# Two expert layers of a hybrid block: roundings of steps 1 and 2 on ScalarE, a row loaded by halves, and a residual sum on VectorE

## Chip, core and metric

One core of one Trainium2 chip. The time is device microseconds of one execution of the whole program, the median over runs. The profile is one further execution, with every instruction's start and duration.

## What is computed

A block of four layers on 1024 tokens of 256 features, in float32, each as `x = x + layer(norm(x))`: a state-space layer with 32 heads, a mixture of experts, a second state-space layer with 64 heads, and the same mixture of experts again. Only the two expert layers are touched:

```
aff     = sigmoid(x @ wa)                      # 16 routed experts
topk_p, topk_i = top_k(aff, 2);  topk_p /= sum(topk_p)
combine = sum(one_hot(topk_i, 16) * topk_p)    # [token, expert]
expert(x) = w2( gelu(x @ g + gb) * (x @ w1 + b1) ) + b2
out     = x + sum of 2 shared experts(x) + sum over 16 experts of combine * expert(x)
```

## The kernel before

Features lie on the partitions for the first products of an expert and tokens on them for the second. Every float32 operand of a large product is split into a rounded part and a remainder, and a product is three matmuls: rounded with rounded, remainder with rounded, rounded with remainder.

An expert layer (`experts(n)`, n = 0 or 1, one such function in the program of each engine) is 36 steps: 18 experts, the two shared ones first, times two halves of 512 tokens. Steps 0 to 3 are the shared experts. A step s passes through these stations:

- TensorE, `up(s)`: 12 matmuls of 128x512 (L722), the gate and the factor, into one of two wide regions of the PSUM. `up(s)` waits until hidden(s - 2) has read the region it writes.
- ScalarE, `gelu(s)` (L1439).
- GpSimd, from step 4 on: the gate times the expert's row of `combine`, which lies broadcast over all partitions in one of four row buffers (L2407, counted by `gated`).
- VectorE, `hidden(s)`: the factor plus its bias, times the gate (L1894, counted by `hid`).
- VectorE, `split_hidden(s)`: the rounded part (L1905, `hid_hi`) and the remainder (L1907, `hid_lo`), into one of two slots of `split_hid`.
- TensorE, `down(s)`: 12 matmuls of 128x256 (L960) that add the expert's output into the PSUM. It waits for `hid_lo` and for the weights' remainder (`down_lo`).

TensorE's order is written out by hand: up(0), up(1), up(2), down(0), up(3), down(1), the transpose of the routing matrix (L975, waits for the router's last result and for hidden(2)), down(2), up(4), and from then on up(s), down(s - 2). The other engines run their own lists and meet TensorE only in the semaphores.

Beside the steps, VectorE computes the router, in two halves: `route_first` behind step 0 (up to L1941) and `route_second` behind step 1 (from L1920 to L1954, some ten small instructions). Every second step ScalarE rounds the weights of the next expert (L1192 twice, L1427) and GpSimd takes their remainders (L2200 twice, L2391); L1427 waits for the `down` that last read its slot. ScalarE copies the transposed routing matrix (L1452) in step 4; the DMA queue of SP stores it to `scratch_e`, waits, and loads it back as broadcast rows of 512 KB, and three times as a narrow matrix for the output biases. The same queue loads the experts' weights. In step 8 GpSimd adds the norm's result v to x (L2411), which the last sums of the layer wait for (`res`). In the first layer GpSimd also prepares constants for the next layer in steps 9, 13 and 17 (`fixed`, L2424, L2429, L2433). In steps 7 and 9 ScalarE, and in steps 10 and 12 VectorE, split the routing matrix for the biases (`share_hi`, `share_lo`, L1460, L1980).

## Time and profile before

| | |
|---|---|
| median of 3 runs | 1076.72 us (1075.82 to 1077.52) |
| the profiled execution | 1076.35 us |
| its span, first to last instruction | 1075.0 us |
| mean granted clock of TensorE | 0.993 |

The span is what the trace covers; 1.35 us of the profiled execution lie around it. In a row of the timeline the first number is the start in us from the span's beginning, the second the duration (of the whole run of like instructions where "xN" is above 1), then engine, line of the kernel, operation, output and inputs with shapes, and in brackets how long the engine sat idle ahead of it and what ended that. PE is TensorE, DVE VectorE, ACT ScalarE, POOL GpSimd, SPq the DMA queue of SP. The ends of matmuls are modelled.

### The profile page before, as it was taken

The page shows a single profiled execution, that of the slowest core. Times are in us where ns is not written, and L with a number is a line of the kernel's source. Part 1 is how long each engine was busy: PE and PEld are TensorE (multiplying, and loading weights), DVE is VectorE, ACT ScalarE, POOL GpSimd, SP SyncE. Part 2 cuts the span into 40 slices and gives each one's busy share as a digit, 9 for nine tenths or more (in the row PEclk, how much of TensorE's full clock was granted, in tenths as well). Part 3 has the DMA queues.
Part 4 walks back from the last instruction along what each step waited for, and adds up shares of the span by engine and source line. Part 5 has one row for each costly group of instructions (what it writes and reads, how often), then busy time and mean ns, then how long its engine had stood idle before and what let it go on. Part 6 is the DMA issues. An engine that isn't in the chain of part 4 may idle for free.

```text
span 1075.0 us, 23860 instructions
## 1 busy us (share of the span) xinstructions
PE 1027.3 (96%) x9886; PEld 852.1 (79%) x9886; DVE 794.6 (74%) x1191; ACT 615.5 (57%) x954; POOL 699.0 (65%) x685
## 2 busy tenths in 40 slices
PE   7899999999999999999999999999899889999998
PEld 6688888888888888888887888888664577788887
DVE  4689888898888888788876785556849864786454
ACT  5888787776867778777645232223883543432221
POOL 4886786886868868688683488654377223295553
PEclk9899999999999999999999999999999999999999
DMA  3312111121121211111020463302031120253411
GB/s 112 112 71 79 50 60 70 41 80 51 60 69 40 80 52 66 63 40 51 2 70 4 117 231 103 122 32 82 36 91 26 30 71 2 78 175 108 118 55 40
DMA packets 47388, 76.28 MB, mean 71 GB/s; under 512 B 11366, under 2 KB 34258, under 8 KB 47282
## 3 DMA queue, kind: packets, MB, share of 16 engines
q1 hardware_dynamic: 47282, 74.77, 21.9%
q8 instruction: 78, 1.28, 0.5%
q14 instruction: 28, 0.23, 0.1%
HBM read 68.46 MB, written 2.36 MB: 66 GB/s over the span
## 4 chain that ended last, share of the span: by engine, by line
PE 63%; DVE 20%; POOL 8%; ACT 4%; issue 3%; SPq 1%; DMA 1%; DVEq 0%; POOLq 0%; ACTq 0%
PE psum L722 33%; PE psum L960 7%; DVE arena L1742 7%; PE psum L694 4%; PE psum L810 4%; PE psum L802 3%; PE psum L855 3%; DVE arena L1779 2%; PE psum L1074 2%; PE psum L1038 1%; SPq L520 1%; PE psum L1108 1%; DVE v L2048 1%; DVE arena L1798 1%; DVE arena L1806 1%
## 5 line engine op out<-in xcount | busy, mean ns | idle before, releaser
L722 PE MATMUL psum<-vT,split 128*128 128x512 f32 x2136 | 538.5, 402 | 8.1 <-DVE arena L1742 5.5
L722 PEld LDWEIGHTS psum<-vT,split 128*128 128x128 f32 x2136 | 390.8, 189 | 97.1 <-DVE arena L1742 7.0
L1742 DVE SCALAR_TENSOR_TENSOR arena<-psum,arena 128x1023 f32<-128x1023 f32 (+2 forms) x208 | 265.7, 1277 | 76.1 <-ACT arena L1267 52.8
L2200 POOL TENSOR_TENSOR split<-arena,split 128x256 fp32r<-128x256 f32 x178 | 134.7, 770 | 63.5 <-ACT split L1192 63.3
L1267 ACT ACTIVATE arena<-psum,arena 128x512 f32<-128x512 f32 x160 | 109.1, 690 | 73.8 <-PE psum L722 72.9
L2407 POOL TENSOR_TENSOR arena<-arena,bcast 128x512 f32<-128x512 f32 x64 | 85.1, 1332 | 93.1 <-ACT arena L1439 82.0
L1439 ACT ACTIVATE arena<-psum,arena 128x512 f32<-128x512 f32 x72 | 49.5, 687 | 164.1 <-PE psum L722 163.1
L1894 DVE SCALAR_TENSOR_TENSOR arena<-psum,arena 128x512 f32<-128x512 f32 x72 | 53.9, 748 | 101.1 <-POOL arena L2407 100.7
L960 PEld LDWEIGHTS psum<-split_down,split_hid 128*128 128x128 f32 x864 | 112.6, 191 | 9.5 <-DVE split_hid L1907 3.7
L960 PE MATMUL psum<-split_down,split_hid 128*128 128x256 f32 x864 | 115.2, 283 | 3.0 <-DVE split_hid L1907 3.0
L2227 POOL TENSOR_TENSOR arena<-arena,v 128x1021 f32<-128x1021 f32 x32 | 76.5, 2390 | 44.6 <-DVE arena L1742 44.4
L1284 ACT ACTIVATE arena<-arena 128x1024 f32<-128x1024 f32 x80 | 84.4, 1058 | 31.4 <-POOL arena L2227 19.8
L694 PE MATMUL psum<-ident,arena 128*128 128x128 f32 x568 | 73.0, 274 | 8.3 <-POOL arena L2257 4.8
L694 PEld LDWEIGHTS psum<-ident,arena 128*128 128x128 f32 x568 | 64.1, 141 | 20.0 <-POOL arena L2257 8.5
L1192 ACT CAST split<-arena 128x256 fp32r<-128x256 f32 x178 | 67.4, 401 | 6.8 <-DMA arena<-in_wd 6.8
L1907 DVE TENSOR_TENSOR split_hid<-arena,split_hid 128x512 fp32r<-128x512 f32 x72 | 67.8, 942 | 2.5
L802 PEld LDWEIGHTS psum<-arena 128*128 128x128 f32 x512 | 61.2, 192 | 2.0
L802 PE MATMUL psum<-arena 128*128 128x128 f32 x512 | 62.5, 275 | 0.0
L810 PE MATMUL psum<-arena 128*64 128x64 f32 x1792 | 61.2, 223 | 0.7 <-POOL arena L2235 0.7
L810 PEld LDWEIGHTS psum<-arena 128*64 128x64 f32 x1792 | 56.3, 138 | 6.3 <-issue 5.1
L2218 POOL TENSOR_TENSOR bcast<-bcast,arena 128x1024 f32<-128x1024 f32 x32 | 60.8, 1900 | 0.0
L1905 DVE CAST split_hid<-arena 128x512 fp32r<-128x512 f32 x72 | 50.0, 695 | 7.9 <-PE psum L960 0.6
(228 smaller groups left out, 1514.8 us busy)
## 6 DMA issues: line engine op xcount, KB each, us to landing
bcast<-scratch_a SPq DMA_DIRECT2D x32, 512.0 KB, 3.7
bcast<-scratch_e SPq DMA_DIRECT2D x32, 512.0 KB, 4.2
arena<-in_w_a SPq DMA_DIRECT2D x16, 768.0 KB, 4.4
arena<-in_wg SPq DMA_DIRECT2D x36, 128.0 KB, 3.6
arena<-in_wu SPq DMA_DIRECT2D x36, 128.0 KB, 3.5
arena<-in_wd SPq DMA_DIRECT2D x36, 128.0 KB, 4.0
arena<-in_wout_a SPq DMA_DIRECT2D x8, 256.0 KB, 2.6
arena<-in_w_b SPq DMA_DIRECT2D x10, 128.0 KB, 4.7
```

The source lines that it names most:

```text
L694: m = pe.transpose(bank[:, i * P:(i + 1) * P], src, ident[:, :])
L722: m = pe.matmul(bank, split[:, t % SPLITS, i, q, :], vT[:, j, q, half * BANK:(half + 1) * BANK], start=(n == 0), stop=(n == 3 * KD - 1))
L802: m = pe.matmul(chunk(bank, i), chunk(cv_a[:, j % 2, 1 + g, :], c), chunk(cv_a[:, j % 2, 3 + g, :], c), start=True, stop=True)
L810: m = pe.matmul(out[half, :], lhs[:, half], rhs, start=True, stop=True)
L960: m = pe.matmul(out_cols(c), split_hid[:, s % 2, ih, (c % 4) * P:(c % 4 + 1) * P], split_down[:, p % DOWNS, iw], start=(p == 0 and c % 2 = ...
L1267: act.activation(tile[:, hs], wide_of(t)[:, hs], ACT.Identity, scale=w[:, TAPS - 1:TAPS], bias=0.0).then_inc(sem["tap0"], 1)
L1284: act.activation(tile, tile, ACT.Silu).then_inc(sem["silu"], 1)
L1742: dve.scalar_tensor_tensor(out=tile[:, s:T], in0=bank[:, 0:T - s], scalar=cw_a[:, j, i, TAPS - 1 - s:TAPS - s], in1=tile[:, s:T], op0=ALU. ...
L1907: dve.tensor_tensor(split_hid[:, s % 2, 1], hid_e[:, s % 2, :], split_hid[:, s % 2, 0].bitcast(F32), ALU.subtract).then_inc(sem["hid_lo"], 1)
L2200: pool.tensor_tensor(split[:, t % SPLITS, 1], raw, split[:, t % SPLITS, 0].bitcast(F32), ALU.subtract).then_inc(sem["split"], 1)
L2227: pool.tensor_tensor(tile, tile, term_of(j, i)[:, far:T], ALU.add).then_inc(sem["light"], 1)
L2407: pool.tensor_tensor(gate, gate, row_buf[b][:, half * BANK:(half + 1) * BANK], ALU.mult).then_inc(sem["gated"], 1)
```

## The change

- In each expert layer the rounded parts of steps 1 and 2 are made by ScalarE, both behind gelu(2). VectorE does hidden(1), hidden(2), the remainder of step 1, `route_second`, the remainder of step 2. All other steps keep their order.
- The first row of `combine` is loaded as two halves of 512 tokens, each with its own semaphore; GpSimd's step 4 waits for the first half. Row 1 is loaded in step 4 of the queue's list in place of step 3, behind the narrow matrices and the weights of an expert.
- x + v is taken from GpSimd's step 8 and done by VectorE in four parts of two token chunks each, behind `split_hidden` in steps 12 to 15, one count of `res` for each.

```diff
--- before.py
+++ after.py
@@ -334,6 +334,10 @@
 
 BIAS_OF = {14: (0, 1, 2, 3), 16: (4, 5, 6, 7)}
 BIAS_HI_AT, BIAS_LO_AT = 3, 5
+
+RESIDUAL_AT = (12, 13, 14, 15)
+
+ROUND_BESIDE = (1, 2)
 SHARE_HI_AT, SHARE_LO_AT = (7, 9), (10, 12)
 
 ROWS_OF_PARTS = (0, 32, 64)
@@ -522,6 +526,13 @@
             def load_row(row, src):
                 b = ROW_AT[row][0]
                 load(f"row{b}", row_buf[b], src.to_broadcast([P, T]))
+
+            def load_first_row(n):
+
+                b = ROW_AT["e", n, 0][0]
+                for half, name in enumerate(("first", f"row{b}")):
+                    ts = slice(half * BANK, (half + 1) * BANK)
+                    load(name, row_buf[b][:, ts], scratch_e[n][0:1, ts].to_broadcast([P, BANK]))
 
             def load_pair(j):
                 if j >= 2:
@@ -595,9 +606,11 @@
                         load("scr_e", scratch_e[n].rearrange("e (c t) -> (e c) t", c=NC),
                              G_["c2"])
                         on.wait_ge(sem["scr_e"], 16 * (n + 1))
+                        load_first_row(n)
+                        rows = 1
                     if n == 0 and LOADED_FROM <= s < LOADED_FROM + TILES_B + 2:
                         load_second_layer(s - LOADED_FROM)
-                    if s >= ROUTED_AT:
+                    if s > ROUTED_AT:
                         while rows < min(E, s // 2 + 1):
                             if rows >= 4:
                                 on.wait_ge(sem["gated"], n_routed(n, 2 * SH + 2 * (rows - 4) + 1))
@@ -1451,6 +1464,15 @@
                         on.wait_ge(sem["exp_step"], n + 1)
                         act.copy(G_["c2"], wide_of(COMB_TURN)[:, 0:P]).then_inc(sem["turned"], 1)
                     gelu(s)
+                    if s == ROUND_BESIDE[-1]:
+                        for p in ROUND_BESIDE:
+                            at = len(STEPS) * n + p
+                            if at >= 2:
+                                on.wait_ge(sem["down"], at - 1)
+                            else:
+                                on.wait_ge(sem["out_split"], 1)
+                            on.wait_ge(sem["hid"], at + 1)
+                            act.copy(split_hid[:, p % 2, 0], hid_e[:, p % 2, :]).then_inc(sem["hid_hi"], 1)
                     if s == BIAS_HI_AT:
                         on.wait_ge(sem["b2"], 48 * (n + 1))
                         act.copy(bias_e[0:ROWS, :], G_["b2"][0:ROWS, :]).then_inc(sem["bias_hi"], 1)
@@ -1903,7 +1925,10 @@
                         on.wait_ge(sem["out_split"], 1)
                     on.wait_ge(sem["hid"], at + 1)
                     dve.tensor_copy(split_hid[:, s % 2, 0], hid_e[:, s % 2, :]).then_inc(sem["hid_hi"], 1)
-                    on.wait_ge(sem["hid_hi"], at + 1)
+                    hidden_lo(s)
+
+                def hidden_lo(s):
+                    on.wait_ge(sem["hid_hi"], len(STEPS) * n + s + 1)
                     dve.tensor_tensor(split_hid[:, s % 2, 1], hid_e[:, s % 2, :], split_hid[:, s % 2, 0].bitcast(F32),
                                       ALU.subtract).then_inc(sem["hid_lo"], 1)
 
@@ -1963,11 +1988,19 @@
                         for q in range(2):
                             statistics(2, q, experts_done)
                     hidden(s)
-                    split_hidden(s)
-                    if s == 1:
+                    if s not in ROUND_BESIDE:
+                        split_hidden(s)
+                    if s == ROUND_BESIDE[-1]:
+                        hidden_lo(1)
                         route_second()
+                        hidden_lo(2)
                     if s == BIAS_AT and n == 0:
                         before_second_layer()
+                    if s in RESIDUAL_AT:
+                        q = RESIDUAL_AT.index(s)
+                        cs = slice(2 * q, 2 * q + 2)
+                        on.wait_ge(sem["ln_v"], NC * (2 * n + 2))
+                        dve.tensor_tensor(x[:, cs, :], x[:, cs, :], v[:, cs, :], ALU.add).then_inc(sem["res"], 1)
                     if s == BIAS_LO_AT:
                         rs = slice(ROWS_OF_PARTS[1], ROWS_OF_PARTS[1] + EXPERTS)
                         on.wait_ge(sem["bias_hi"], n + 1)
@@ -1989,7 +2022,7 @@
                     on.wait_ge(sem["pair"], n + 1)
                 else:
                     on.wait_ge(sem["down"], len(STEPS) * n + STEP_OF[EXPERTS - 1, q // 2] + 1)
-                on.wait_ge(sem["res"], n + 1)
+                on.wait_ge(sem["res"], NC // 2 * (n + 1))
                 dve.tensor_tensor(x[:, 2 * q:2 * q + 2, :],
                                   psum[:, 4 * BANK + 2 * q * D:4 * BANK + (2 * q + 2) * D].rearrange(
                                       "p (c d) -> p c d", c=2),
@@ -2403,12 +2436,12 @@
                         b, count = ROW_AT["e", n, i]
                         gate = gate_e[:, s % 3, :]
                         on.wait_ge(sem["gelu"], len(STEPS) * n + s + 1)
-                        on.wait_ge(sem[f"row{b}"], count)
+                        if i == 0 and half == 0:
+                            on.wait_ge(sem["first"], 16 * (n + 1))
+                        else:
+                            on.wait_ge(sem[f"row{b}"], count)
                         pool.tensor_tensor(gate, gate, row_buf[b][:, half * BANK:(half + 1) * BANK],
                                            ALU.mult).then_inc(sem["gated"], 1)
-                    if s == BIAS_AT:
-                        on.wait_ge(sem["ln_v"], NC * (2 * n + 2))
-                        pool.tensor_tensor(x[:, :, :], x[:, :, :], v[:, :, :], ALU.add).then_inc(sem["res"], 1)
                     if n == 0 and s in FIXED_AT:
                         fixed(FIXED_AT.index(s))
```

(A line that adds `first` to the list of semaphores is left out.)

## Rows read from the trace of the kernel before

**Rows 1.** The page, part 1: busy us, share of the span, instructions.

```profile
PE 1027.3 (96%) x9886; PEld 852.1 (79%) x9886; DVE 794.6 (74%) x1191; ACT 615.5 (57%) x954; POOL 699.0 (65%) x685
```

**Rows 2.** Busy time by stretch: length, engines (instructions), PE clock, DMA share, GB/s.

```profile
933.00:1067.00 134.00, 134.00 (x757) 116.46 (x756) 79.03 (x97) 37.05 (x76) 81.21 (x75) 1.00 0.34 106
```

**Rows 3.** Timeline of TensorE, first expert layer.

```profile
593.47 1.60 PE L960 MATMUL psum<-split_down,split_hid 128*128 128x256 f32 x12
594.91 2.96 PE L722 MATMUL psum<-vT,split 128*128 128x512 f32 x12
597.71 1.60 PE L960 MATMUL psum<-split_down,split_hid 128*128 128x256 f32 x12
599.57 0.30 PE L975 MATMUL psum<-ident,arena 128*128 128x128 f32 x1 [0.26 <-DVE arena L1894]
601.16 1.70 PE L960 MATMUL psum<-split_down,split_hid 128*128 128x256 f32 x12 [1.29 <-DVE split_hid L1907]
...
609.74 2.96 PE L722 MATMUL psum<-vT,split 128*128 128x512 f32 x12
```

**Rows 4.** Timeline of VectorE, first expert layer.

```profile
593.39 0.74 DVE L1894 SCALAR_TENSOR_TENSOR arena<-psum,arena 128x512 f32<-128x512 f32 x1
...
594.63 0.69 DVE L1907 TENSOR_TENSOR split_hid<-arena,split_hid 128x512 fp32r<-128x512 f32 x1
595.24 0.40 DVE L1920 TENSOR_REDUCE arena<-arena 128x8 f32<-128x128 f32 x1
...
597.54 0.29 DVE L1949 TENSOR_TENSOR arena<-arena 128x128 f32<-128x128 f32 x1
...
598.18 0.58 DVE L1954 TENSOR_TENSOR arena<-arena 128x128 f32<-128x128 f32 x1
...
599.98 1.12 DVE L1907 TENSOR_TENSOR split_hid<-arena,split_hid 128x512 fp32r<-128x512 f32 x1
...
607.43 0.75 DVE L1894 SCALAR_TENSOR_TENSOR arena<-psum,arena 128x512 f32<-128x512 f32 x1 [4.41 <-POOL arena L2407]
```

**Rows 5.** Timeline of GpSimd, first expert layer.

```profile
597.87 1.48 POOL L2200 TENSOR_TENSOR split<-arena,split 128x256 fp32r<-128x256 f32 x2 [4.55 <-ACT split L1192]
599.83 0.72 POOL L2391 TENSOR_TENSOR split_down<-arena,split_down 128x256 fp32r<-128x256 f32 x1 [0.48 <-ACT split_down L1427]
606.04 1.29 POOL L2407 TENSOR_TENSOR arena<-arena,bcast 128x512 f32<-128x512 f32 x1 [5.48 <-DMA bcast<-scratch_e]
```

**Rows 6.** Timeline of ScalarE, first expert layer.

```profile
596.51 0.69 ACT L1439 ACTIVATE arena<-psum,arena 128x512 f32<-128x512 f32 x1 [3.55 <-PE psum L722]
...
599.90 0.27 ACT L1452 COPY arena<-psum 128x128 f32<-128x128 f32 x1
...
616.16 0.61 ACT L1460 CAST split_gate<-arena 82x512 fp32r<-82x512 f32 x1
```

**Rows 7.** Timeline of TensorE around steps 12 and 16, first layer.

```profile
633.74 1.59 PE L960 MATMUL psum<-split_down,split_hid 128*128 128x256 f32 x12
635.46 3.06 PE L722 MATMUL psum<-vT,split 128*128 128x512 f32 x12
...
651.55 1.60 PE L960 MATMUL psum<-split_down,split_hid 128*128 128x256 f32 x12
653.24 3.07 PE L722 MATMUL psum<-vT,split 128*128 128x512 f32 x12
```

**Rows 8.** Timeline of GpSimd, steps 8 and 13 of the first layer.

```profile
622.59 4.63 POOL L2411 TENSOR_TENSOR x<-x,v 128x2048 f32<-128x2048 f32 x1
...
644.21 4.63 POOL L2424 TENSOR_SCALAR_AFFINE_SELECT arena<-arena 128x512 f32<-128x512 f32 x5
```

**Rows 9.** Timeline of TensorE, second expert layer.

```profile
931.56 1.70 PE L960 MATMUL psum<-split_down,split_hid 128*128 128x256 f32 x12 [1.29 <-DVE split_hid L1907]
```

**Rows 10.** DMA queue of SP, first layer; landing of the second layer's rows.

```profile
601.75 0.82 SPq L520 DMA_DIRECT2D bcast<-scratch_e  x2
...
DMA to landing us min/median/max: 3.6/4.0/7.9
```

More of the change, by code:

```diff
@@ L359 @@
  tap0 tap term light silu z decay decay_act expo expo_sel expd ud state square sq_sum nrm normed decay_pool nar_zero ln_bias
- turned pair bias_hi bias_lo share_hi share_lo gelu gated hid hid_hi hid_lo down down_hi down_lo ones_e router res x_out exp_step
+ turned pair first bias_hi bias_lo share_hi share_lo gelu gated hid hid_hi hid_lo down down_hi down_lo ones_e router res x_out exp_step
  bconst cw_half fixed pad piece masked masked_p y_zero gated_hi gated_lo wo_hi wo_lo out_split heads ud_b st_half tile_y y_out squared gates rms x_b x_a x_s out_lo x_lo sq_acc sq""".split()
```

## Prediction

> **What bounds the kernel now.** I read the page first: TensorE is busy 96% of the span, far above any other engine [rows 1]. A change on VectorE, ScalarE, GpSimd or in the queues can therefore only pay where TensorE stands still for one of them, so the next view was busy time by stage. From 933 us to 1067 us, nearly all of the second expert layer, TensorE is busy 134.00 of 134.00 us with a granted clock of 1.00, its 2.4 GHz level [rows 2]. What is left is the start of each expert layer and a few points of the first. The timeline of TensorE alone gives them.
>
> A step's second product normally hands over to the next step's first products after 1.44 us (593.47 to 594.91) [rows 3]. The second product of step 1 starts at 597.71 and would be through at 599.15; the router's transpose comes only at 599.57, and behind it the second product of step 2 only at 601.16, with 1.29 us of idle that ended with L1907, VectorE's remainder of step 2 [rows 3]. The second layer has the same wait, again 1.29 us, at 931.56 [rows 9]. Later in the first layer there are two more: 633.74 + 1.44 = 635.18 but the next product starts at 635.46 (0.28 us, step 12), and 651.55 + 1.44 = 652.99 against 653.24 (0.25 us, step 16) [rows 7]. I found no other stall of TensorE in either layer between the ramp and the last two steps, so this list is all the change can win: about 1.9 us in each ramp, and 0.53 us in the first layer.
>
> **Part 1, rounding by ScalarE.** Before, VectorE does in order: hidden 1 (593.39), rounding, remainder 1 (594.63 to 595.32), the router's second half (from 595.24; its last instruction, L1954, ends at 598.18 + 0.58 = 598.76), hidden 2, rounding, remainder 2 (599.98 + 1.12 = 601.10) [rows 4]. TensorE starts 0.06 us behind that. After the change, step by step:
>
> - Hidden 2 follows hidden 1 at once. Its gelu is out by 592.96, since ScalarE was idle for 3.55 us ahead of 596.51 [rows 6], and its products lie ahead of the second product that TensorE began at 593.47 [rows 3]. Hidden 1 is out at 594.13; hidden 2 runs from 594.05 to 594.80, as neighbouring instructions overlap by 0.08 (595.32 against 595.24 above).
> - ScalarE rounds step 1 from 594.17. The nearest row is its own cast of 512 columns, 0.61 us [rows 6], so it ends at 594.78. Step 2 must also wait for the second product of step 0 (593.47 + 1.60 = 595.07) and ends at 595.68. ScalarE's next work is the gelu at 596.51, which waits for TensorE; the two casts lie in that idle time and cost nothing. Were it gone, they would cost up to 1.2 us there.
> - Remainder 1: 594.81 to 595.50. The router's half starts at 595.42, 0.18 us later than before. Step 1's second product, at 597.71, does not notice.
> - The router's instructions now lie 0.18 us later against GpSimd, and here is the doubtful price. GpSimd runs two L2200 in 1.48 us from 597.87, 0.74 each [rows 5]. L1954 took 0.58 us in that time and ended 0.15 behind the end of the first (597.87 + 0.74 = 598.61); remainder 2 took 1.12 instead of 0.69 and ended 0.55 behind GpSimd's L2391 (599.83 + 0.72 = 600.55) [rows 4, 5]. I read this as taking turns: a VectorE instruction with two operands in SBUF waits until the GpSimd instruction in progress ends, and the other way round. L1949 moves to 597.72, still ahead of 597.87, and holds GpSimd off until 598.01; the two L2200 then end near 599.25 (an estimate: each needs 0.6 once it has its turn, and one small router instruction falls between). L1954 ends 0.15 later, at 599.40.
> - Remainder 2 follows from 599.32 and needs 0.69 us: 600.01. L2391 comes at 599.83 and finds it running. TensorE has done the transpose in between and starts at 600.07 in place of 601.16: a gain of 1.09, of which I take 1.05.
>
> Bounds: nothing, if L2391 or the L2200 get in ahead, for then remainder 2 again ends at 600.55 + 0.55 = 601.10; and 1.84, if no VectorE instruction waits (router out at 598.65, remainder at 599.26, TensorE at 599.32). I take the middle since the rows fix the order by 0.15 us. The second layer repeats the picture [rows 9], so twice: 2.10.
>
> The Trainium skill (SBUF — State Buffer, Who interferes with whom) states that a VectorE instruction with two SBUF inputs contends with a GpSimd instruction that reads SBUF, and that the second to issue is blocked until the first has finished. The 0.58 and 1.12 us agree; that issue order alone decides is why the bound of nothing gets a chance of its own below.
>
> **Part 2, the first row by halves.** The queue issues two transfers of half size where it had one row, sends row 1 behind three transfers of the combine matrix and three of weights, and so issues one transfer more. GpSimd waited 5.48 us for row 0, until 606.04 [rows 5], 4.29 us behind the issue at 601.75 [rows 10]. But nobody on TensorE waits there: hidden 4 is out at 607.43 + 0.75 = 608.18, and step 6 starts at 609.74 [rows 3, 4]. With TensorE 1.05 earlier it needs hidden 4 by 608.69, still 0.5 us to spare with the row as late as before. The scratch store hardly moves: the copy L1452 stands at 599.90, and ScalarE does another cast ahead of it that waits for TensorE. So part 2 is worth nothing, and the slack is what covers it. Row 1 is needed by GpSimd in step 6, behind weight work, with more than 2 us in hand; the added issue delays later weights by about 0.4 us, which GpSimd's relief below covers.
>
> **Part 3, x + v by VectorE.** L2411 holds GpSimd for 4.63 us from 622.59 [rows 8]; every product of GpSimd behind it, and through hidden 10 the 0.28 us stall at 635.46, is its work. Without it hidden 10 is out some 4 us earlier, and the stall goes: 0.28. It matters twice, because an earlier TensorE would otherwise run into the same late hidden 10 and give its first-layer 1.05 back. The second layer had no such stall: nothing there. The four new additions are 128x512 with both operands in SBUF; the nearest rows are L1907's 0.69 alone and 1.12 in GpSimd's way [rows 4]. They stand in steps 12 to 15, where VectorE normally waits for GpSimd, so VectorE hides them. What they cost is GpSimd's time: in step 13 five selects take 4.63 us [rows 8], and hidden 14 behind them already makes step 16 0.25 late. One addition falls there, but work that now meets the selects (a remainder of the shares) has moved out ahead of them. I take 0, between a gain of 0.25 and a loss of 1.4 (two additions of 0.69).
>
> **Sum.** 2 x 1.05 + 0.28 + 0 = 2.4 us. The profiled execution took 1076.35, so 1073.95; the median of the runs shown is 0.37 higher, so **1074.3**, 0.22% faster.
>
> **Rivals.**
>
> - *GpSimd gets in first.* L1949 is only 0.15 us ahead of L2200. If it loses, L1954 ends near 599.9, L2391 slips in, and remainder 2 ends at 601.1 as before. For: that is just what happened before. In both layers: only 0.28 is left, 1076.4 (chance 0.14). In one: 1075.4 (0.10).
> - *Less waiting than I think.* If the shared access costs nothing at the new times, 1.84 twice plus 0.28 and a little of step 16: 1073.0 to 1073.4 (0.12). Against: L1954 would meet an L2200 at nearly any time.
> - *The additions lock GpSimd out* in step 13, and step 16 starts 1.4 later: 1075.7 (0.08).
> - *Slower: half a row that comes late.* Part 2 makes two transfers of one. If the first half landed later than 4.85 us after its issue, hidden 4 would miss 608.69 and step 6 would stall one for one, in both layers. At 6.05 us the whole gain is gone; beyond 7.1 us the kernel is measurably slower; at the 7.9 us which the slowest row took [rows 10] the stall is 3.0 per layer, and 1074.3 + 6.0 = 1080.3. For: rows in flight have taken that long. Against: it is the first transfer in an empty queue, and the whole row needed 4.29. Chance 0.08, with whatever else could make it slower.
>
> The Trainium skill (DMA: Bandwidth & Descriptors, Rules for kernel authors) advises large transfers over many small ones, which speaks against the halves. No run here shows half a row yet.
>
> **Chances.** The forecast itself, 1073.8 to 1074.8, has 0.48. About 0.2% (2.15 us) is what a measurement of this kernel can tell from no change; that line is 1074.57, inside the forecast's own range. I give three quarters of it to the far side: 0.36 + 0.12 = 0.48 faster; 0.12 + 0.14 + 0.10 + 0.08 = 0.44 the same; 0.08 slower. The range, 1073.2 to 1076.5, takes in all but the slower case and the edge of the fastest.
>
> **What the profile would show.** Right: two ScalarE casts near 594.2 and 595.1; hidden 2 directly behind hidden 1; the second product of step 2 near 600.1 with idle of about 0.5 ahead of it; no gap at step 12; GpSimd's first product near 605; L2411 gone and four additions between 638 and 660. Wrong: remainder 2 with over 1 us or starting after 599.8; a TensorE idle ended by hidden 4 at step 6; a gap at step 16 of over 0.6 us. The prediction falls if TensorE's start of step 2's second product moves by less than 0.5 us, or if the gain is given back at steps 6, 12 or 16.

## The result, and the profile after

The changed kernel took 1075.20 us (median of 22 runs, 1072.33 to 1079.78) against 1077.87 for the kernel before (22 runs, 1074.69 to 1080.30). The ratio is 0.9979, with a 95% interval from 0.9970 to 0.9989: faster by 0.21%, just past what a measurement of this kernel can tell from no change. The forecast was 1074.3, faster by 0.22%. The size agrees, but the way to it does not: the ramps (the start of each expert layer) gave what was forecast, a new stall at step 6 took part of it back, and part of the measured gain does not lie in the expert layers at all. Both medians lie about 1 us above the numbers of the forecast, which started from three runs of the kernel before (1076.72).

The profiled execution of the changed kernel took 1074.34 us, its span 1073.0. In the listings L735 is the first product (L722 before), L973 the second (L960), L988 the router's transpose (L975), L1916 a hidden tile (L1894), L1932 a remainder (L1907), L1475 the new casts, L1975 and L1979 two of the router's last instructions (L1950, L1954), L2233 and L2424 GpSimd's remainders of weights (L2200, L2391), L2003 the new additions, L2443 GpSimd's product with a row (L2407).

First TensorE's timeline in the first expert layer, the answer to [rows 3] (start, length, engine, line, operation, and in brackets the idle time ahead and what ended it):

```profile
595.34 1.60 PE L973 MATMUL psum<-split_down,split_hid 128*128 128x256 f32 x12
597.19 0.33 PE L988 MATMUL psum<-ident,arena 128*128 128x128 f32 x1 [0.25 <-DVE arena L1979]
597.79 1.70 PE L973 MATMUL psum<-split_down,split_hid 128*128 128x256 f32 x12 [0.27 <-DVE split_hid L1932]
599.33 5.76 PE L735 MATMUL psum<-vT,split 128*128 128x512 f32 x24
604.94 1.60 PE L973 MATMUL psum<-split_down,split_hid 128*128 128x256 f32 x12
607.42 3.06 PE L735 MATMUL psum<-vT,split 128*128 128x512 f32 x12 [0.89 <-DVE arena L1916]
```

The 1.29 us of idle ahead of step 2's second product is 0.27. Below it is a stall that before did not have: step 6 starts 0.89 us late, behind hidden 4. Times from the start of a span can't be compared between two executions here, because the stage ahead ran at another clock. By stretch, of the changed kernel, then of the one before (length, then PE, its weight loads, VectorE, ScalarE, GpSimd; the last three columns are the granted clock, the DMA share and GB/s):

```profile
0.00:50.00 50.00, 40.48 (x202) 31.40 (x203) 28.96 (x45) 34.21 (x56) 31.48 (x53) 1.00 0.38 121
760.00:850.00 90.00, 80.30 (x1233) 48.40 (x1234) 70.83 (x93) 54.59 (x90) 54.14 (x34) 0.94 0.17 42
```

```profile
0.00:50.00 50.00, 40.96 (x180) 31.65 (x181) 28.96 (x45) 32.54 (x52) 29.35 (x52) 0.93 0.32 103
760.00:850.00 90.00, 79.36 (x1191) 47.15 (x1189) 71.03 (x95) 55.74 (x91) 55.41 (x35) 0.98 0.17 41
```

The granted clock of 0.93 against 1.00 stands in the first 50 us, where nothing was changed. So I measure each expert layer from its own first product of step 1, which starts at 587.77 and 918.17 before and at 585.40 and 916.66 after. Lengths in us, read from TensorE's timeline, for every kernel that was run (the runs are explained in the next section; "ramp" ends where step 2's second product starts; "step 6" is from there to the first product of step 6, 8.58 when nothing stands still; "9-12" and "12-16" go from the first product of the one step to that of the other, 12.72 and 17.43 when nothing stands still; "sum" goes from the first product of step 1 to that of step 18):

```
                        first layer                                      second layer
                        ramp   step 6  9-12   12-16  sum    store        ramp   sum    both
before                  13.39   8.58   13.00  17.78  74.52  1.56 whole   13.39  73.79  148.31
changed                 12.39   9.63   12.72  17.48  74.09  3.39 split   12.38  72.79  146.88
e1 changed again        12.40   9.08   12.72  17.64  73.71  3.35 split   12.40  72.80  146.51
e11 changed again       12.40  10.13   12.72  17.78  74.91  3.66 split   12.37  72.77  147.68
e2 part 1               12.37   8.58   13.08  17.76  73.57  1.56 whole   12.39  72.80  146.37
e3 parts 1, 3           12.40   9.83   12.72  17.66  74.50  3.53 split   12.40  72.81  147.31
e4 parts 1, 2           12.38   8.99   14.76  17.77  75.78  3.19 split   12.36  72.77  148.55
e8 part 3               13.39  10.11   12.72  17.93  75.92  1.57 whole   13.39  73.78  149.70
e5 fetch moved          12.36   8.57   12.72  17.58  73.01  1.56 whole   12.37  72.77  145.78
e6 copy first           11.59   9.19   12.72  17.78  73.15  3.16 split   11.57  71.98  145.13
e10 copy first again    11.57   9.66   12.72  17.76  73.58  3.44 split   11.59  72.00  145.58
e9 copy first, fill     11.41   9.47   12.72  17.78  73.26  2.46 split   11.58  72.05  145.31
e12 copy first, wide    11.58   8.58   12.72  17.46  72.12  1.57 whole   11.62  72.32  144.44
e7 before, copy first   12.68   8.63   13.45  17.78  74.42  1.56 whole   12.68  73.08  147.50
```

The column "store" is the time from SP's issue of the scratch store, through which the routed rows travel, to the issue of the row that waits for it; "split" says that the store's packets came in two parts, shown below. The gain in both layers is 148.31 - 146.88 = 1.43 us, and 1.80 and 0.63 in two more profiled executions of the same kernel: the ramps bring 2.01 of it and steps 9 to 16 of the first layer 0.58, step 6 takes 1.05 back and small shifts 0.1.

**The ramp.** VectorE's timeline, the answer to [rows 4], and ScalarE's and GpSimd's [rows 5, 6]:

```profile
591.02 1.40 DVE L1916 SCALAR_TENSOR_TENSOR arena<-psum,arena 128x512 f32<-128x512 f32 x2
592.44 0.69 DVE L1932 TENSOR_TENSOR split_hid<-arena,split_hid 128x512 fp32r<-128x512 f32 x1
593.05 0.42 DVE L1945 TENSOR_REDUCE arena<-arena 128x8 f32<-128x128 f32 x1
...
595.41 0.29 DVE L1974 TENSOR_TENSOR arena<-arena 128x128 f32<-128x128 f32 x1
595.62 0.70 DVE L1975 TENSOR_TENSOR arena<-arena 128x8 f32<-128x8 f32 x1
596.35 0.20 DVE L1977 RECIPROCAL arena<-arena 128x8 f32<-128x8 f32 x1
596.59 0.55 DVE L1979 TENSOR_TENSOR arena<-arena 128x128 f32<-128x128 f32 x1
597.06 0.68 DVE L1932 TENSOR_TENSOR split_hid<-arena,split_hid 128x512 fp32r<-128x512 f32 x1
```

```profile
591.79 0.62 ACT L1475 CAST split_hid<-arena 128x512 fp32r<-128x512 f32 x1 [1.20 <-DVE arena L1916]
592.74 0.62 ACT L1475 CAST split_hid<-arena 128x512 fp32r<-128x512 f32 x1 [0.33 <-PE psum L973]
```

```profile
595.50 1.49 POOL L2233 TENSOR_TENSOR split<-arena,split 128x256 fp32r<-128x256 f32 x2 [4.56 <-ACT split L1205]
597.46 0.87 POOL L2424 TENSOR_TENSOR split_down<-arena,split_down 128x256 fp32r<-128x256 f32 x1 [0.47 <-ACT split_down L1440]
605.21 1.30 POOL L2443 TENSOR_TENSOR arena<-arena,bcast 128x512 f32<-128x512 f32 x1 [6.88 <-DMA bcast<-scratch_e]
```

Both hidden tiles follow each other, the two casts lie in ScalarE's idle time, and the router starts behind the first remainder. VectorE and GpSimd still wait for each other: L1975, on a tile of 8 columns, takes 0.70 us and ends at 596.32, just behind the end of GpSimd's first L2233 (595.50 + 0.74 = 596.24). Where GpSimd came later, as in e6 below, the same instruction took 0.16. The second remainder runs alone in 0.68, and now it is GpSimd's L2424 that waits (0.87 where L2391 took 0.72). The Trainium skill (SBUF — State Buffer, Who interferes with whom) says that issue order decides who blocks, and that the other waits for the whole instruction; L1975's 0.70 and the remainder's 0.68 agree.

**Step 6.** SP's queue, the answer to [rows 10], and then the DMA packets from the store's issue to the row's issue (the window 597.85 to 601.25 in 40 cells of 0.085 us; first tenths of the 16 engines, then GB/s):

```profile
597.85 0.36 SPq L524 DMA_DIRECT2D scratch_e<-arena  x1
601.24 0.82 SPq L524 DMA_DIRECT2D bcast<-scratch_e  x2
```

```profile
GB/s 0 0 0 0 0 0 0 0 0 6 349 283 217 61 0 0 0 0 0 0 0 0 0 0 0 6 6 12 6 12 6 0 0 0 0 0 0 0 0 0
DMA packets 145, 0.08 MB, mean 24 GB/s; under 512 B 16, under 2 KB 144, under 8 KB 144
q8 instruction: 1, 0.02, 2.3%
```

The store moves in five cells, from 598.62 to 599.04, and then a few packets trickle behind, one or two in a cell, from 599.98 to 600.48. 6 GB/s over 0.085 us is one packet of 512 bytes, so the six cells hold eight; the store's 144 packets are 128 of 512 bytes and 16 small ones, eight and one for each of 16 engines. One engine's share is late. In the same window stands one packet of queue q8, code: 2.3% of 16 x 3.4 us is 1.25 us on one engine. A finer cut of the window has it start at 598.74 to 598.78, so it ends near 600.01, which is where the trickle begins. Over the execution q8 moves 1.28 MB in 78 packets; over TensorE's 9886 products and 9886 weight loads that is 65 bytes each, so I take it for TensorE's program. Its pace fits: from 400 to 500 us TensorE runs 944 products and q8 moves 7 packets, from 600 to 700 us 557 and 4, from 800 to 900 us 2376 and 19.

### The profile page after: what moved, and what is told of

Its sections match the earlier page's. It is cut to its first block, busy times and chain, and to the rows that moved or that the text cites. A ratio compares the mean times of both kernels' runs of the same rounds, so it can differ in the third digit from the quotient of the medians.

```text
span 1073.0 us, 23864 instructions
## 1 busy us (share of the span) xinstructions
PE 1025.8 (96%) x9886; PEld 851.0 (79%) x9886; DVE 791.0 (74%) x1195; ACT 618.0 (58%) x958; POOL 687.5 (64%) x683
## 3 DMA queue, kind: packets, MB, share of 16 engines
q8 instruction: 78, 1.28, 0.5%
HBM read 68.46 MB, written 2.36 MB: 66 GB/s over the span
## 4 chain that ended last, share of the span: by engine, by line
PE 67%; DVE 20%; POOL 5%; ACT 4%; issue 3%; DMA 1%; SPq 0%; DVEq 0%; POOLq 0%; ACTq 0%
PE psum L735 35%; PE psum L973 8%; DVE arena L1764 6%; PE psum L707 4%; PE psum L823 4%; PE psum L815 4%; PE psum L868 3%; DVE arena L1801 2%; PE psum L1087 2%; PE psum L1051 1%; PE psum L1121 1%; DVE arena L1820 1%; DVE arena L1828 1%; DVE arena L1811 1%; DVE v L2081 1%
## 5 line engine op out<-in xcount | busy, mean ns | idle before, releaser
L735 PE MATMUL psum<-vT,split 128*128 128x512 f32 x2136 | 536.0, 400 | 7.4 <-DVE arena L1764 5.3
L735 PEld LDWEIGHTS psum<-vT,split 128*128 128x128 f32 x2136 | 388.7, 188 | 96.0 <-DVE arena L1764 7.5
L2233 POOL TENSOR_TENSOR split<-arena,split 128x256 fp32r<-128x256 f32 x178 | 131.7, 753 | 63.4 <-ACT split L1205 63.2
L2443 POOL TENSOR_TENSOR arena<-arena,bcast 128x512 f32<-128x512 f32 x64 | 86.9, 1359 | 103.1 <-ACT arena L1452 90.7
L1916 DVE SCALAR_TENSOR_TENSOR arena<-psum,arena 128x512 f32<-128x512 f32 x72 | 53.7, 748 | 105.8 <-POOL arena L2443 105.4
L973 PEld LDWEIGHTS psum<-split_down,split_hid 128*128 128x128 f32 x864 | 112.6, 191 | 7.4 <-DVE split_hid L1932 1.7
L973 PE MATMUL psum<-split_down,split_hid 128*128 128x256 f32 x864 | 115.2, 283 | 0.9 <-DVE split_hid L1932 0.9
L1932 DVE TENSOR_TENSOR split_hid<-arena,split_hid 128x512 fp32r<-128x512 f32 x72 | 63.7, 884 | 2.4
L2268 POOL TENSOR_TENSOR arena<-arena 128x512 f32<-128x512 f32 x32 | 34.0, 1065 | 31.3 <-DVE arena L1781 31.1
```

What stands on the lines that cost most here:

```text
L735: m = pe.matmul(bank, split[:, t % SPLITS, i, q, :], vT[:, j, q, half * BANK:(half + 1) * BANK], start=(n == 0), stop=(n == 3 * KD - 1))
L973: m = pe.matmul(out_cols(c), split_hid[:, s % 2, ih, (c % 4) * P:(c % 4 + 1) * P], split_down[:, p % DOWNS, iw], start=(p == 0 and c % 2 = ...
L2233: pool.tensor_tensor(split[:, t % SPLITS, 1], raw, split[:, t % SPLITS, 0].bitcast(F32), ALU.subtract).then_inc(sem["split"], 1)
L2443: pool.tensor_tensor(gate, gate, row_buf[b][:, half * BANK:(half + 1) * BANK], ALU.mult).then_inc(sem["gated"], 1)
```

## The experiments

Each kernel ran on the same chip as the runs of the kernel before that it is compared with. A single run spreads by 7 us, and most of that goes with the mean granted clock of the run, between 0.984 and 0.997: within one kernel and one call, a straight line through 231 runs gives 0.60 us for 0.001 of clock. So the table gives the ratio, and also the difference to before at equal clock by that line, with its 95% bounds:

```
                        runs  ratio   95%              clock, before's   at equal clock
e1 changed again         12   0.9974  0.9960..0.9987   0.9931  0.9904    -1.36 +- 0.8 us
e11 changed again        12   0.9989  0.9975..1.0002   0.9910  0.9902    -1.12 +- 0.8
e2 part 1                12   0.9981  0.9965..0.9997   0.9928  0.9904    -0.71 +- 0.7
e3 parts 1, 3            12   0.9970  0.9955..0.9985   0.9923  0.9904    -1.73 +- 0.6
e4 parts 1, 2            12   0.9982  0.9968..0.9996   0.9933  0.9904    -0.41 +- 0.9
e5 fetch moved           12   1.0015  0.9999..1.0030   0.9865  0.9907    -1.17 +- 0.6
e6 copy first            10   0.9975  0.9958..0.9992   0.9906  0.9907    -2.83 +- 0.7
e10 copy first again     12   0.9968  0.9952..0.9985   0.9928  0.9902    -1.75 +- 0.9
e9 copy first, fill       6   0.9945  0.9928..0.9962   0.9952  0.9902    -3.34 +- 1.4
e12 copy first, wide     12   0.9993  0.9972..1.0013   0.9887  0.9911    -2.01 +- 0.9
```

The theory after the first look: the ramps give 1.0 us each; the scratch store was late in the first layer of this one execution, and that cost step 6. The rival: in the changed kernel something always collides with that store. The first experiment decided for the rival, and those behind it look for what collides.

**e1, the changed kernel as it is.** 

> The changed kernel once more, to see what of its trace repeats. My theory: the ramp (from the start of step 1's products to the second product of step 2) is a fixed 12.4 us in both layers, and the 0.89 us stall at step 6 of the first layer came from a single slow store of the routing matrix (3.39 us from issue to the next load, against 1.56 to 1.91 in the three other places), so it is gone here and step 6 follows 8.58 us behind in both layers. Rival: the first layer's store is always slow in the changed kernel, because its narrow loads or code loads now collide with it; then the stall of about 0.9 is there again. Time against the kernel before: 0.997 to 0.999 either way.

Ramps 12.40 and 12.40; the store took 3.35 us and step 6 stood 0.35 us, so the late store was not a single case and the theory fell. e11 is the same kernel once more, on another chip:

> The changed kernel on the same chip as the two beside it, for the comparison of times: 0.997 to 0.999 of before. Ramp 12.4, slow store and 0.3 to 0.9 us of stall at step 6 of the first layer, as in both its traces so far.

Ramps 12.40 and 12.37, store 3.66, step 6 1.39 late. The late store is there each time, its price differs.

**e2, part 1 alone.** Halves and additions undone:

```diff
-                        load_first_row(n)
...
-                    if s > ROUTED_AT:
+                    if s >= ROUTED_AT:
...
-                        dve.tensor_tensor(x[:, cs, :], x[:, cs, :], v[:, cs, :], ALU.add).then_inc(sem["res"], 1)
...
+                        pool.tensor_tensor(x[:, :, :], x[:, :, :], v[:, :, :], ALU.add).then_inc(sem["res"], 1)
```

> Part 1 alone: whole rows, x + v on GpSimd. My theory: the ramp is 12.4 us in both layers (13.39 before). In the second layer the gain stays. In the first it is given back: steps 9 to 12 and 12 to 16 grow, because the 4.63 us sum on GpSimd makes hidden 10 late, so that step 18 starts no more than 0.3 us earlier than before, counted from the ramp's start (74.2 to 74.6 against 74.52). Rival: the sum on GpSimd has more slack than that, and step 18 is a full 1.0 us earlier in the first layer too (73.5). Time: 0.999 by mine, 0.998 by the rival.

The ramps alone give 74.52 - 73.57 = 0.95 and 0.99 us. The store was quick (597.55 to 599.11), the row came whole, and step 6 did not wait: with a store on time the halves have nothing to win. The stalls at steps 12 and 16 are about as before, 13.08 - 12.72 = 0.36 and 17.76 - 17.43 = 0.33, so the ramp was not given back: my theory missed, and its rival's 73.5 came.

**e3, parts 1 and 3.** Only the halves undone, as in e2. 

> Parts 1 and 3, the first row loaded whole and row 1 right behind it, as before. My forecast held part 2 to be worth nothing: step 6 then follows 8.58 us behind the second product of step 2 in both layers, with the store as fast as usual. Rival: with the ramp 1 us shorter hidden 4 has no slack left without the halves, and step 6 stalls by 0.2 to 0.9 us in each layer (8.8 to 9.5). In the second layer of the changed kernel hidden 4 ended 0.68 ahead of step 6, and the whole row should land about 0.8 later than its first half, which speaks for a stall of 0.1 there.

The store is as late as with them (3.53), so the halves are not its cause. Step 6 stands 1.10 us, within the 0.35 to 1.39 of the three executions with halves. Behind its issue the row took 605.35 - 601.30 = 4.05 us, halves 3.97 in the profiled execution of the changed kernel and 3.47 in e1: what the halves save of a late store is a few tenths at most, and the runs do not fix it. In the second layer, with a quick store, the whole row cost nothing (72.81 against 72.79). Over both layers of all traces, GpSimd's first product came 3.4 to 4.6 us behind the issue of half a row, and 4.0 to 4.3 behind that of a whole one in before, e2 and e3 (4.3 to 5.4 in e7 and e8).

**e4, parts 1 and 2.** Only the additions undone, as in e2. 

> Parts 1 and 2, x + v as one instruction on GpSimd in step 8. My theory, as for part 1 alone: the first layer gives its ramp back at steps 9 to 12 (13.5 to 14.3 us against 12.72 without a stall), while the second layer, which has no constants to prepare, keeps it. Rival: the halves bring GpSimd's list forward enough that the sum costs nothing, 12.72 in both layers. Time against before: 0.999 by mine, 0.998 by the rival.

The store is late again (3.19), and here it is dear. GpSimd's addition (L2442 there), first e4, then e2, where the same addition (L2437) met a quick store:

```profile
618.04 1.43 POOL L2228 TENSOR_TENSOR split<-arena,split 128x256 fp32r<-128x256 f32 x2 [3.41 <-ACT split L1205]
...
621.36 4.64 POOL L2442 TENSOR_TENSOR x<-x,v 128x2048 f32<-128x2048 f32 x1
```

```profile
619.03 4.62 POOL L2437 TENSOR_TENSOR x<-x,v 128x2048 f32<-128x2048 f32 x1
```

The rows and the weights behind them go through SP's queue in order, so a late store delays weights, GpSimd gets them late (3.41 us of idle), its 4.64 us addition comes 2.2 us later (36.1 us behind the first product of step 1, against 33.9), and TensorE loses 14.76 - 12.72 = 2.04 us between steps 9 and 12. Of the 2.2 us the store can bring 1.6, as 3.19 in place of 1.56; e4 also has the transfer that part 2 adds to the queue, so what the late store costs by itself is not shown. With part 3, a late store cost nothing at steps 9 to 12 (12.72 in e3, e6 and all executions of the changed kernel).

**e5, the fetch moved.** Twelve of TensorE's fillers, two matrix instructions each, are left out ahead of the first expert layer; their products of ones are not used by anything:

```diff
-BUSY_NORM = ((12, 4, 4, 0), (5, 5, 5, 0), (0, 0, 0, 5), (5, 5, 5, 0))
+BUSY_NORM = ((12, 4, 4, 0), (1, 1, 1, 0), (0, 0, 0, 5), (5, 5, 5, 0))
```

> The changed kernel with 12 filler matmuls fewer ahead of the first expert layer, so that every later block boundary of TensorE's code lies 24 instructions later in its program and the code transfer that falls on the first layer's store moves behind it by about 1.4 us. My theory: the store of the routing matrix is slow in the first layer (3.2 to 3.5 us from issue to the next load, in four of four traces with that code transfer 0.1 to 0.5 us behind its data) because of that transfer; here it takes about 1.56 us, step 6 follows 8.58 us behind the second product of step 2, and step 18 comes at 73.1 us from the ramp's start (74.09 and 73.71 in the two traces so far). Rival: the store is slow for another reason, 3.2 us again, and step 6 stalls by 0.3 to 0.9.

The code packet starts at 603.1, 2.5 us behind the store's last packet. It moved by 2.7 us against the first product of step 1 (16.1 in place of 13.4), where about 1.4 was expected. The store was issued 12.42 us behind that product, as in the kernel before, and it took 1.56 us: its time of issue is not what makes it late. No stall is left behind the ramp: 73.01, 1.08 us less than the changed kernel. But the kernel is not faster. The fillers had kept TensorE's clock up; first e5, then the changed kernel:

```profile
560.00:600.00 40.00, 35.39 (x185) 29.25 (x184) 26.85 (x59) 19.45 (x36) 16.43 (x31) 0.91 0.02 3
```

```profile
560.00:600.00 40.00, 37.70 (x219) 31.44 (x218) 27.95 (x61) 19.48 (x36) 16.51 (x31) 1.00 0.02 5
```

A mean of 0.91 says that the clock lay at its lower level for a part of these 40 us. The expert layer starts at 586.97 in place of 585.40, 1.57 us later, of which some 0.3 may come from a fall of the clock near 28 us (e11, which had one there too, starts at 585.66).

**e6, the copy of the turned matrix first.** On ScalarE, step 4, ahead of the weights' casts, so that these and GpSimd's L2233 come later:

```diff
-                    if s >= 2 and s % 2 == 0:
-                        expert_weights(n, s // 2 + 1)
                     if s == COMB_TURN:
                         on.wait_ge(sem["exp_step"], n + 1)
                         act.copy(G_["c2"], wide_of(COMB_TURN)[:, 0:P]).then_inc(sem["turned"], 1)
+                    if s >= 2 and s % 2 == 0:
+                        expert_weights(n, s // 2 + 1)
```

> The changed kernel with one edit on ScalarE: in step 4 the copy of the transposed routing matrix stands ahead of the weights' casts, so that GpSimd's two remainders of those weights also come after the router. My theory of the shared access: no GpSimd instruction then meets the router or remainder 2, the 0.70 us instruction L1975 takes 0.16 and L1979 0.29 in place of 0.55, and the second product of step 2 starts 0.7 to 0.8 us earlier in both layers (ramp 11.6 to 11.7 against 12.39). The store comes 0.4 earlier. Rival: the router's instructions are slow by themselves and nothing moves (12.4).

TensorE then has no idle in either ramp, and L1975 and L1979 run undisturbed:

```profile
595.95 0.16 DVE L1975 TENSOR_TENSOR arena<-arena 128x8 f32<-128x8 f32 x1
596.15 0.20 DVE L1977 RECIPROCAL arena<-arena 128x8 f32<-128x8 f32 x1
596.38 0.29 DVE L1979 TENSOR_TENSOR arena<-arena 128x128 f32<-128x128 f32 x1
596.60 0.68 DVE L1932 TENSOR_TENSOR split_hid<-arena,split_hid 128x512 fp32r<-128x512 f32 x1
```

0.70 + 0.55 against 0.16 + 0.29 is 0.80 us, and the ramps are 0.80 and 0.81 shorter. The waiting of VectorE for GpSimd is thus what was left of the ramp's stall. The store was late here too (3.16). e10 is the same kernel again:

> The copy-first kernel once more, on the same chip as the run beside it: ramp 11.6 in both layers, the slow store and 0.2 to 0.6 us of stall at step 6 of the first layer by my theory of the code transfer, none by the theory that the slow store is a matter of luck. Time against before 0.996 to 0.998, and 0.9985 against the changed kernel.

Ramps 11.57 and 11.59, store 3.44, step 6 0.93 late.

**e7, the kernel before with that edit alone.** 

> The kernel before with that same edit on ScalarE alone, none of the three parts. My theory: L1954 takes 0.29 in place of 0.58 and remainder 2 0.69 in place of 1.12, so the ramp shortens from 13.39 to about 12.7 in both layers: a good half of what part 1 brought came from meeting GpSimd at another moment. Rival: the order on VectorE is all there is to it, 13.4.

The ramps lose 0.71 us each, to 12.68, with 0.87 of idle left: without part 1 the order of VectorE sets them. The expectation took this for a good half of what part 1 brought. The ramps say otherwise: out of GpSimd's way they take 12.68 us without part 1 and 11.6 with it, in its way 13.39 and 12.40, so the new order is worth 1.0 to 1.1 us either way and GpSimd's 0.7 to 0.8 comes on top. One run, 1076.65.

**e8, part 3 alone.** The ramp as before, additions on VectorE. 

> Part 3 alone: x + v in four parts on VectorE, all else as before. My theory: ramp 13.39, steps 9 to 12 in the first layer 12.72 in place of 13.00, steps 12 to 16 17.4 to 17.8, step 18 at 74.0 to 74.3 against 74.52; nothing in the second layer. Rival: the four additions in steps 12 to 15 hold GpSimd off while it prepares the constants, and steps 12 to 16 grow to over 18.2.

Ramps 13.39 as before, store quick, step 12 without its stall, step 16 with 0.34 of idle. The 10.11 up to step 6 have no idle time in them; the granted clock from 600 to 620 us was 0.92 in this execution, so its first layer, 75.92 where 74.0 to 74.3 was expected, says nothing on the sum. One run, 1079.43.

**e9, copy first and more fillers.** Four fillers more ahead of the first expert layer's norm and four ahead of its narrow products, which move the code packet forward instead of back:

```diff
-BUSY_NORM = ((12, 4, 4, 0), (5, 5, 5, 0), (0, 0, 0, 5), (5, 5, 5, 0))
+BUSY_NORM = ((12, 4, 4, 0), (9, 5, 5, 0), (0, 0, 0, 5), (5, 5, 5, 0))
...
+                if k == 1:
+                    keep_busy(bank, 4)
```

> The copy-first kernel with 8 filler matmuls more on TensorE ahead of the first expert layer, in places where it idled 0.6 us, so that the code transfer comes earlier and is past the DMA engine before the store. My theory: store 1.56 us in the first layer, no stall at step 6 (8.58), ramp 11.6, step 18 at 72.2 to 72.6 from the ramp's start, 2 us earlier than in the kernel before; second layer as in the copy-first kernel (71.98). Rival: the store is slow whatever the code transfer does, 0.4 us of stall at step 6 and 73.1. Time against before: 0.996 to 0.998.

The packet now starts ahead of the store's block, and still one engine's share comes behind it; but it ends earlier, and so the store takes 2.46 in place of 3.2 to 3.5, not the 1.56 that was expected. From 597.50 on, in cells of 0.0625 us:

```profile
GB/s 0 0 0 0 0 0 262 0 0 0 0 0 0 57 213 279 271 123 41 0 0 8 8 8 8 8 0 8 16 0 0 0 0 0 0 0 0 0 0 0
q8 instruction: 1, 0.02, 2.3%
```

The cell with 262 is the start of the code packet: 597.92 by a finer cut, and it ends at 598.86. The trickle starts in the cell from 598.81 to 598.87. Step 6 still stood 0.73 us. These six runs had the highest clock of all, 0.9952, and the best ratio.

**e12, copy first and wider fillers.** The copy first, and each group of five fillers made one product of 512 columns and one of 128:

```diff
-                keep_busy(bank, BUSY_NORM[k][q])
+                if k == 1 and q < 3:
+                    on.wait_ge(sem["const"], 1)
+                    pe.matmul(bank[:, 0:4 * P].rearrange("p (r c) -> p r c", r=4), ones[:, :],
+                              ones[:, :].unsqueeze(1).to_broadcast([P, 4, P]), start=True, stop=True)
+                    keep_busy(bank, 1)
+                else:
+                    keep_busy(bank, BUSY_NORM[k][q])
```

> The changed kernel with the copy of the turned matrix ahead of the weights' work on ScalarE in step 4, and the fillers of TensorE ahead of the first expert layer made wider: each of the three groups of five 128-column products of ones becomes one of 512 columns and one of 128, the same 640 columns in 18 matrix instructions fewer. Theory, a packet of TensorE's code that crosses the scratch store: 24 instructions fewer moved that packet from 13.3 to 16.1 us behind the first product of step 1, so 18 fewer move it to about 15.4, behind the store, which is issued at 12.0 and through at 13.6. The store then takes 1.56 us, TensorE does not stand at step 6, and the first layer takes 72.1 to 72.5 us to the first product of step 18, the second 72.0; the granted clock from 560 to 600 us stays at 1.00, as the columns are the same. Ratio to the kernel before near 0.996. Rival, the store is late because it is issued earlier or for what stands around it in its queue: 3.2 to 3.5 us again, 0.4 to 0.9 us of idle at step 6, the first layer 73.2 to 73.6. Rival, fewer instructions lower the clock by themselves: 0.91 from 560 to 600 as in the kernel that left the fillers out, and a ratio at or over 1.

Together the two layers are the shortest of all, 144.44 us, 3.87 less than before: no stall in the ramps, and in the first layer a store of 1.57 us and no stall at steps 6 and 12. In the second layer step 6 came 0.19 us late, behind a half row that took 4.63 us from its issue to GpSimd's first product. The clock from 560 to 600 us was 1.00. TensorE, first layer:

```profile
598.85 0.27 PE L994 MATMUL psum<-ident,arena 128*128 128x128 f32 x1
599.04 1.70 PE L979 MATMUL psum<-split_down,split_hid 128*128 128x256 f32 x12
600.58 5.76 PE L741 MATMUL psum<-vT,split 128*128 128x512 f32 x24
606.18 1.60 PE L979 MATMUL psum<-split_down,split_hid 128*128 128x256 f32 x12
607.62 2.96 PE L741 MATMUL psum<-vT,split 128*128 128x512 f32 x12
```

Three things missed. The second layer took 72.32 us and not 72.0. The packet starts at 600.96, 13.5 us behind the first product of step 1 and not 15.4. And the ratio is 0.9993 [0.9972, 1.0013]: its runs had a mean clock of 0.9887 against 0.9911. At equal clock it is 2.0 us faster by the line above, less than the 3.87 of the layers; what takes the rest is not settled.

**The store and the code packet.** In the eight first layers with a split store, the packet's end (its start by the fine cut plus its share of engine time) can be set beside the first cell of the trickle:

```
                 store    code packet       trickle's          packet's start
                 issued   starts   ends     first cell         behind the issue
changed          597.85   598.76   600.02   599.98 to 600.06   0.91
e1               597.72   598.76   600.03   599.93 to 600.01   1.04
e3               597.77   599.31   600.26   600.16 to 600.25   1.54
e4               597.70   598.75   599.82   599.76 to 599.84   1.05
e6               597.72   598.88   599.86   599.78 to 599.86   1.16
e9               597.50   597.92   598.86   598.81 to 598.87   0.42
e10              599.67   601.03   601.90   601.89 to 601.98   1.36
e11              598.12   599.19   600.73   600.69 to 600.78   1.07
```

In all eight the late share starts where the code packet ends. In the six with a whole store the packet starts when the store's last packet has gone: 1.19 us behind the issue in e2, 1.51 in e12, 1.59 in e7, 2.19 in before, 2.36 in e8, 3.69 in e5. Leaving out TensorE's instructions ahead (e5) moved the packet behind the store and made the store whole; adding some (e9) moved packet and trickle forward together. The Trainium skill (DMA: Bandwidth & Descriptors, Queues, rings and completion order) says that a DMA engine goes round the queues that have work for it, a whole packet at a time, where a packet is a batch of descriptors; one engine's nine small transfers behind one long transfer of code agree with that.

Three stores of the second layer were late too, and only these: 1.91 us in before, 2.03 in e8, 2.19 in e7, the kernels without part 1. No q8 packet is near them, but each met a code packet of 8 KB of another queue, q14, and eight packets follow its end. Before, from 930.59 on in cells of 0.048 us:

```profile
GB/s 0 0 0 0 0 0 0 0 0 0 0 0 0 0 0 172 0 32 139 214 279 290 215 97 22 0 0 21 21 21 21 0 0 0 0 0 0 0 0 0
q14 instruction: 1, 0.01, 1.9%
```

The cell with 172 is the start of the code packet, 931.31 to 931.35; 1.9% of 16 x 1.91 us is 0.58, so it ends at 931.89 to 931.93, and the trickle starts in the cell from 931.88 to 931.93. So of the 28 stores in the 14 traces eleven were late, and each of these met a code packet; none of the 17 others has one ahead of the end of its last packet. What is not settled is why a packet that starts 1.36 or 1.54 us behind the issue (e10, e3) still finds its engine's share unmoved, while those at 1.19 and 1.51 (e2, e12) do not: e12's whole store fits the packet's place behind it, but e12 did not move the packet as it was meant to. Up to step 8, e2 and e3 run the same program, and one store was whole and the other split. In these two and e12 the packet starts 13.6, 14.0 and 13.5 us behind the first product of step 1, in the other split ones without e9 13.1 to 13.5. So the quick stores of e2 and e12, one execution each, can't be credited to their edits: where the two come this close, small shifts decide.

## Why the prediction was right or wrong, point by point

**The ramp: right, 1.00 us for the 1.05 forecast, in both layers.** Hidden 2 behind hidden 1, the two casts in ScalarE's idle time, the router behind remainder 1, an undisturbed remainder 2 of 0.69, GpSimd's L2391 (now L2424) waiting for it, about 0.5 us of idle left: each is in the rows above (0.68; 0.87; 0.25 + 0.27). Within that, who waits was a little off. I let one small router instruction fall between and had it cost nothing; it was the one that waited, 0.70 in place of 0.16. The router's end came 0.75 us later against the first product of step 1 than before (597.14 - 585.40 against 598.76 - 587.77), the forecast had 0.64: this is the 0.1 between the 1.09 that the forecast worked out and the 1.00. The bound of nothing (GpSimd first) did not occur in any ramp of a kernel with part 1; the bound of 1.84 is nearly what e6 reached, 1.80 and 1.82, by moving GpSimd. The rival that took this bound was added up wrongly: 2 x 1.84 + 0.28 under 1076.72 is 1072.8 and not 1073.0 to 1073.4.

**Part 2: the step that failed.** "The scratch store hardly moves": its issue did not, 12.42 us behind the first product of step 1 before and 12.45 after. But it landed 1.8 us later, 3.39 in place of 1.56 us behind the issue, since TensorE's code packet, 14.6 us behind that product before and 13.4 after, came forward with TensorE and met the store on one engine. The slack of 0.5 us at step 6 that was to cover part 2 was used up and 0.35 to 1.39 us more. A TensorE idle ended by hidden 4 at step 6 is one of the forecast's own signs of being wrong, and in the first layer it took back what the ramp had won (1.05 against 1.00). The slower rival had the right place and form, a late first row that stalls step 6 one for one, but another cause: half a row took 3.97, 3.47 and 4.23 us behind its issue in the three executions, well inside the 4.85 allowed (4.80 by the forecast's own rows), and in the second layer, where the store stays quick, there is no stall. I checked the queues that the change itself fills, and not the one that is filled as TensorE's program goes on.

**Part 3: right at step 12, wrong on its second reason.** The stall at step 12 is gone (12.72 for 13.00). Step 16 gained 0.3 in the profiled execution and 0 in e11 where the forecast had 0 between -0.25 and +1.4; the additions took 0.68 to 1.22 us and cost TensorE nothing:

```profile
639.20 0.68 DVE L2003 TENSOR_TENSOR x<-x,v 128x512 f32<-128x512 f32 x1
644.41 1.13 DVE L2003 TENSOR_TENSOR x<-x,v 128x512 f32<-128x512 f32 x1
652.14 1.22 DVE L2003 TENSOR_TENSOR x<-x,v 128x512 f32<-128x512 f32 x1
656.14 0.68 DVE L2003 TENSOR_TENSOR x<-x,v 128x512 f32<-128x512 f32 x1
```

The claim that without part 3 the first layer "would run into the same late hidden 10 and give its first-layer 1.05 back" is refuted by e2: 13.08 against 13.00, so 0.08 is given back, as GpSimd's work moved forward along with the ramp. Only e4, with a late store and the halves, lost more than that at steps 9 to 12 (2.04).

**The sum: its size agrees, for a part by accident.** Forecast 2.4; in the layers 1.43 (1.80, 0.63 in the repeats): the two ramps 2.01, step 12 0.28, step 16 0.30, less 1.05 up to step 6, and 0.1 of small shifts. The medians differ by 2.7 us. The kernels with part 1 on the chip of e1 to e4 ran at mean clocks of 0.9923 to 0.9933 against 0.9904, which is 1.1 to 1.7 us by the line above. In the traces of the two kernels no stage that was changed lies at a lowered clock, so no step of mine accounts for it; whether the shorter ramps bring it or chance did is open.

## What to carry to other kernels

When an edit moves the busiest engine forward, everything that it triggers by its place in the program moves too, the fetch of its own code included; look at what else is on the DMA engines around each short transfer that someone waits for. Hold a small transfer with 0.5 us of slack as exposed, and give each stage its own clock-free measure, from a product to a product, before a gain of 0.2% is read from medians. An instruction that is moved past a neighbour on the shared port should be tried on the other side as well: moving GpSimd's work behind the router (e6) won another 0.8 us in each ramp, most of what the change itself did.

## What the runs showed of the hardware that was not expected

A 16 KB packet of code keeps one DMA engine for 0.9 to 1.5 us, and a store of 64 KB that meets it takes 2.5 to 3.7 us in place of 1.56; with an 8 KB packet it took 1.9 to 2.2. An instruction on 8 columns waits for GpSimd like one on 512 (0.70 in place of 0.16). Leaving out 24 small products of ones lowered the granted clock from 1.00 to 0.91 over 40 us, while e12, with 18 products fewer and others made wider, kept 1.00. The mean clock of a run varies from 0.984 to 0.997 with nothing changed, at 0.60 us for 0.001: 7 us between runs of one kernel, three times what this change was about.
